# A slot table of an expert layer: its columns from a bf16 product and a minimum, one copy and one scaling moved to ScalarE, and its products issued a round sooner

## The diff under test

The column table is no longer made from a second table (`tmpQ`) summed by an f32 product. `bcM` holds each partition's number minus 256 in bf16; its product with `Pm` gives the row minus 256 for a filled slot and 0 for an empty one, and one operation adds 256 and takes the minimum with 128 to 135 (`vflt`). ScalarE multiplies `tmpP` by the first weight, where VectorE computed the marks a second time and multiplied them, and ScalarE copies the row list to `ordI`. VectorE takes the last group's variance at the head of round 9 rather than behind the tables. The product of `tmpP` moves from the end of the loop into round 10, ahead of the last group's `turn`; that of `iof` now stands ahead of the column product, and both stand ahead of `turn_max`. Fillers (`busy`) fall from 7 products to 5. The renaming of semaphores is left out.

```diff
@@ -136,11 +136,11 @@
         iof = at("iof", [128, NSLOT], F32)
         ioi = at("ioi", [128, NSLOT], I32)
         vint = at("vint", [128, NSLOT + 8], I32)
-        vneg = at("vneg", [128, NSLOT], F32, off[0] - 4 * (NSLOT + 8))
-        tmpQ = at("tmpQ", [128, NSLOT], F32, off[0] - 8 * NSLOT - 4 * 8)
+        vflt = at("vflt", [128, NSLOT], F32, off[0] - 4 * (NSLOT + 8))
         bcI = at("bcI", [128, 1], I32)
         bcF = at("bcF", [128, 1], F32)
         bcB = at("bcB", [128, 1], BF16)
+        bcM = at("bcM", [128, 1], BF16)
         etF = at("etF", [1, 32], F32)
         ST = at("ST", [128, 2, 8], F32)
         KC = at("KC", [128, 8], F32)
@@ -478,13 +478,16 @@
                     w.wait_ge(d_absw, 1)
                     mm(bank[6][:, 16:17], ones[:, :], S[:, 10:11]).then_inc(p_route, 1)
                 if n == 8:
-                    w.wait_ge(d_place, 3)
+                    w.wait_ge(d_place, 4)
                     mm(bank[6][0:1, 0:NSLOT], bcB[:, :], Pm[:, :]).then_inc(p_route, 1)
                 if n == 10:
                     w.wait_ge(d_parts, 2)
-                    w.wait_ge(d_ord, 1)
+                    w.wait_ge(a_ord, 1)
                     mm(bank[6][:, 18:20], ones[:, :], S[:, 46:48])
                     turn(bank[6][:, 384:512], tpos[:, :]).then_inc(p_route, 1)
+                    w.wait_ge(a_sel, 1)
+                    w.wait_ge(a_zg, 8)
+                    mm(bank[3][:, 0:NSLOT], ones[:, :], tmpP[:, :], True, False)
                 if n > 2 and n - 1 < 8:
                     hidden(n - 1)
                 i = n - 2
@@ -512,17 +515,14 @@
                     last.then_inc(p_rst, 1)
 
 
-            w.wait_ge(d_tab, 1)
+            w.wait_ge(d_sel, 1)
+            mm(bank[3][:, 0:NSLOT], ones[:, :], iof[:, :], False, True).then_inc(p_tab, 1)
             w.wait_ge(d_var, 8)
-            mm(bank[4][0:1, 0:NSLOT], ones[:, 0:1], tmpQ[:, :]).then_inc(p_tab, 1)
-            w.wait_ge(a_zg, 8)
-            w.wait_ge(d_sel, 2)
-            mm(bank[3][:, 0:NSLOT], ones[:, :], tmpP[:, :], True, False)
+            mm(bank[4][0:1, 0:NSLOT], bcM[:, :], Pm[:, :]).then_inc(p_tab, 1)
             turn_max(0, bank[5], S[:, 180:181])
             busy(1, bank[2], WbTh[:, :], xTh[:, 0, :])
             spread_max(0, bank[5])
-            mm(bank[3][:, 0:NSLOT], ones[:, :], iof[:, :], False, True).then_inc(p_tab, 1)
-            busy(6, bank[2], WbTh[:, :], xTh[:, 0, :])
+            busy(4, bank[2], WbTh[:, :], xTh[:, 0, :])
 
             def shared_up(n):
                 j, q, b = n // 4, n % 4, n % 2
@@ -532,7 +532,7 @@
                 if n >= 2:
                     w.wait_ge(a_sg, n - 1)
                 if n == 1:
-                    w.wait_ge(d_tab, 2)
+                    w.wait_ge(d_tab, 1)
                     w.wait_ge(a_tab, 1)
                 mm(BG[b], SHh[0][:, ws], x_half(0, j), True, False)
                 mm(BG[b], SHl[0][:, ws], x_half(0, j), False, False)
@@ -918,6 +918,8 @@
                     w.wait_ge(k_const, PART)
                     cp(bcF[:, :], bcI[:, :]).then_inc(d_place, 1)
                     cp(bcB[:, :], bcI[:, :]).then_inc(d_place, 1)
+                    w.wait_ge(d_place, 1)
+                    ts(bcM[:, :], bcF[:, :], 256.0, None, SUB).then_inc(d_place, 1)
                     after(n_tmp)
                     n_tmp = step(ts(tmpP[:, :], iof[:, :], S[:, 42:43], None, ALU.is_equal))
                     after(n_tmp)
@@ -927,14 +929,11 @@
                     n_ = step(tt(tsc[:, :], tpos[:, :], fwr[:, :], MUL))
                     w.wait_ge(d_rt, n_)
                     red(S[:, 47:48], tsc[:, :], ADD).then_inc(d_parts, 1)
-                    w.wait_ge(d_place, 3)
-                    ts(tmpP[:, :], iof[:, :], S[:, 42:43], S[:, 38:39], ALU.is_equal, MUL).then_inc(d_sel, 1)
                 if n == 9:
-                    w.wait_ge(d_sel, 1)
+                    variance(7)
+                    w.wait_ge(d_place, 4)
                     after(n_et)
                     ts(iof[:, :], iof[:, :], S[:, 43:44], S[:, 39:40], ALU.is_equal, MUL).then_inc(d_sel, 1)
-                    w.wait_ge(p_route, 3)
-                    cp(ordI[:, :], bank[6][0:1, 0:NSLOT]).then_inc(d_ord, 1)
                 if 2 <= n and n - 1 < 8:
                     hidden(n - 1)
                 if n == 2:
@@ -960,10 +959,8 @@
                     variance(n - 2)
                     scaled(n - 3)
                 else:
-                    variance(n - 2)
-                    if n == 9:
-                        w.wait_ge(k_tab, 1)
-                        stt(tmpQ[:, :], vneg[:, :], bcF[:, :], Pm[:, :], ADD, MUL).then_inc(d_tab, 1)
+                    if n == 8:
+                        variance(6)
                     scaled(n - 3)
                     largest_xn(n - 4)
                 if n == 4:
@@ -1023,8 +1020,9 @@
             e.reciprocal(S[:, 183:184], S[:, 182:183]).then_inc(d_inv, 1)
             w.wait_ge(d_rt, n_alpha)
             ts(S[:, 180:181], S[:, 182:183], S[:, 142:143], None, MUL).then_inc(d_sc, 1)
-            w.wait_ge(p_tab, 1)
-            tt(colI[:, :], bank[4][0:1, 0:NSLOT], vneg[0:1, :], SUB).then_inc(d_tab, 1)
+            w.wait_ge(p_tab, 2)
+            w.wait_ge(k_tab, 1)
+            stt(colI[:, :], bank[4][0:1, 0:NSLOT], 256.0, vflt[0:1, :], ADD, ALU.min).then_inc(d_tab, 1)
 
             def shared_hidden(n):
                 w.wait_ge(p_su, n + 1)
@@ -1373,6 +1372,11 @@
                     do(sq[:, i % 2, :], AZ, ACT.Square, bias=KC[:, 5:6]).then_inc(a_sq, 1)
                     w.wait_ge(d_rows, 1)
                     do(xnT[:, cols(i)], AZ, ACT.Identity, scale=S[:, 8:9], bias=KC[:, 6:7]).then_inc(a_zg, 1)
+                if n == 8:
+                    w.wait_ge(d_place, 4)
+                    do(tmpP[:, :], tmpP[:, :], ACT.Identity, scale=S[:, 38:39]).then_inc(a_sel, 1)
+                    w.wait_ge(p_route, 3)
+                    do(ordI[:, :], bank[6][0:1, 0:NSLOT]).then_inc(a_ord, 1)
                 for _ in range(SPLITS[n] if n >= 9 else 0):
                     b = split % 8
                     w.wait_ge(s_stg[b], 16 * (split // 8 + 1))
@@ -1411,7 +1415,7 @@
                 if j < 6:
                     round_xn(j + 2)
                 if j == 1:
-                    w.wait_ge(p_tab, 2)
+                    w.wait_ge(p_tab, 1)
                     do(Wt[:, :], bank[3][:, 0:NSLOT]).then_inc(a_tab, 1)
                 if 1 <= j < 9:
                     i = j - 1
@@ -1598,7 +1602,7 @@
                 if n == 0:
 
                     w.wait_ge(k_const, PLACES)
-                    ts(vneg[:, :], vint[:, 0:NSLOT], -1.0, 0.0).then_inc(k_tab, 1)
+                    ts(vflt[:, :], vint[:, 0:NSLOT], 1.0, 0.0).then_inc(k_tab, 1)
                 for _ in range(SPLITS[n]):
                     hi, lo = ((wst[:, split % WRING, 0, :], wst[:, split % WRING, 1, :]) if split < NG else
                               (SHh[split - NG][:, :], SHl[split - NG][:, :]) if split < NR - 1 else (SD[:, 0, :], SD[:, 1, :]))
```

More of the change, by code:

```diff
@@ L206, in program @@
             sem(n) for n in ("d_xl", "d_wt", "d_rows", "d_hid", "d_var", "d_xn", "d_mx1"))
-        d_rt, d_w2, d_hot, d_absw, d_place, d_parts, d_tern, d_ord, d_et = (
-            sem(n) for n in ("d_rt", "d_w2", "d_hot", "d_absw", "d_place", "d_parts", "d_tern", "d_ord", "d_et"))
-        k_tab, d_tab, p_tab, d_sel, a_tab = sem("k_tab"), sem("d_tab"), sem("p_tab"), sem("d_sel"), sem("a_tab")
+        d_rt, d_w2, d_hot, d_absw, d_place, d_parts, d_tern, a_ord, d_et = (
+            sem(n) for n in ("d_rt", "d_w2", "d_hot", "d_absw", "d_place", "d_parts", "d_tern", "a_ord", "d_et"))
+        k_tab, d_tab, p_tab, d_sel, a_tab, a_sel = sem("k_tab"), sem("d_tab"), sem("p_tab"), sem("d_sel"), sem("a_tab"), sem("a_sel")
         k_whi, k_wlo, k_rst = sem("k_whi"), sem("k_wlo"), sem("k_rst")
```

## The computation

```python
def _L0_ffn_ref(x, weight, gamma, beta):
    mu = jnp.mean(x, axis=-1, keepdims=True)
    var = jnp.mean(jnp.square(x - mu), axis=-1, keepdims=True)
    xn = (x - mu) * jax.lax.rsqrt(var + EPS) * gamma + beta
    xq = _fake_quant_act(xn)            # scale = max|xn| / 127 over all of xn
    wq = _ternary_quant_weight(weight)
    return jnp.einsum('bsi,oi->bso', xq, wq)

def _L1_cond_ref(x, router_logits, skill_gate, skill_up, skill_down, shared_gate, shared_up, shared_down):
    rw = jax.nn.softmax(router_logits.astype(jnp.float32), axis=-1)
    w, sel = jax.lax.top_k(rw, TOP_K)   # two experts for each row of the batch
    w = w / w.sum(axis=-1, keepdims=True)
    dense_w = jnp.zeros((B, E), x.dtype).at[jnp.arange(B)[:, None], sel].add(w)
    # out[b] = sum over experts e of dense_w[b, e] * mlp_e(x[b]), plus the shared mlp
    ...

x = x + _L0_ffn_ref(_L0_cond_ref(x, cond_8, ...), ...)
x = x + _L1_ffn_ref(_L1_cond_ref(x, cond_8, ...), ...)
```

## The kernel as it stood

| what | value |
| --- | --- |
| time, median of 3 runs | 390.87 us (390.05 to 392.49) |
| the profiled execution: time, span of the trace | 391.34 us, 389.6 us |
| mean granted TensorE clock | 0.943 of full |
| busy TensorE, VectorE, ScalarE, GpSimd | 87%, 86%, 66%, 59% |
| chain that ended last, by engine | PE 63%, DVE 14%, POOL 8%, issue 6%, DMA 5%, ACT 3% |

### Profiler output for the unedited kernel

The page is one execution under the profiler, slowest core; times in us unless marked ns, Lnnn a source line. Parts: engine busy times, 40 slices in busy tenths (PEclk is TensorE's granted clock), DMA queues, the critical chain, the costliest instruction groups (busy, mean ns, idle before and its releaser), DMA issues.

```text
span 389.6 us, 6162 instructions
## 1 busy us (share of the span) xinstructions
PE 340.3 (87%) x1725; PEld 280.6 (72%) x1725; DVE 334.5 (86%) x698; ACT 256.2 (66%) x335; POOL 230.8 (59%) x409
## 2 busy tenths in 40 slices
PE   7998798989999999999999999999999991006997
PEld 6775445758898998989898887888678660003897
DVE  4599979985999999989999989866789699979894
ACT  3455578846566566565765654565577899999760
POOL 3787793987457393745556112332187599993551
PEclk8999969999999999999999999999999996555999
DMA  5997979945353352533432002400000000000022
GB/s 150 355 371 236 314 252 311 358 155 215 110 181 143 119 209 109 167 158 116 177 142 108 1 3 71 147 0 2 1 0 3 0 0 1 0 0 1 2 110 108
DMA packets 20276, 47.77 MB, mean 123 GB/s; under 512 B 3216, under 2 KB 9360, under 8 KB 17680
## 3 DMA queue, kind: packets, MB, share of 16 engines
q1 hardware_dynamic: 18768, 47.16, 34.6%
q10 hardware_dynamic: 1472, 0.20, 0.3%
HBM read 33.10 MB, written 12.58 MB: 117 GB/s over the span
## 4 chain that ended last, share of the span: by engine, by line
PE 63%; DVE 14%; POOL 8%; issue 6%; DMA 5%; ACT 3%; POOLq 1%; DVEq 0%; SPq 0%; ACTq 0%
PE ps L398 62%; DMA C<-C 3%; POOL G L1702 2%; DVE S L773 2%; POOL t L1564 2%; POOL G L1564 2%; DVE unread L1285 2%; PE ps L395 2%; DMA wbr<-in_L_cond_W_base_dram 1%; DVE C L770 1%; POOL t_i L1564 1%; DVE Hl L764 1%; DVE xnT L764 1%; DVE xTl L764 1%; DVE hs L764 1%
## 5 line engine op out<-in xcount | busy, mean ns | idle before, releaser
L1651 POOL CAST xg<-XT 128x64 fp32r x264 | 79.4, 349 | 55.4 <-DVE Hl L764 25.3
L398 PE MATMUL ps<-xg,Wr 128*128 128x384 f32 (+1 forms) x480 | 98.5, 353 | 1.4 <-POOL xg L1651 1.0
L398 PEld LDWEIGHTS ps<-xg,Wr 128*128 128x128 f32 x480 | 85.8, 188 | 8.6 <-POOL xg L1651 1.4
L1328 ACT ACTIVATE Hh<-HbS 128x512 fp32r<-128x512 f32 (+2 forms) x72 | 56.6, 786 | 45.7 <-DVE HbS L764 45.5
L764 DVE TENSOR_TENSOR HbS<-Gb,ps 128x512 f32<-128x512 f32 (+2 forms) x72 | 63.3, 879 | 21.0 <-PE ps L398 18.5
L1328 ACT ACTIVATE Gb<-ps 128x512 f32<-128x512 f32 (+2 forms) x72 | 54.2, 753 | 28.2 <-PE ps L398 26.5
L764 DVE TENSOR_TENSOR Hl<-HbS,Hh 128x768 fp32r<-128x768 f32 (+2 forms) x57 | 55.3, 970 | 2.1 <-ACT Hh L1328 1.8
L770 DVE SCALAR_TENSOR_TENSOR C<-ps,Wt,C 128x32 f32 x264 | 52.5, 279 | 2.7 <-PE ps L398 2.4
L1567 POOL TENSOR_TENSOR Hl<-HbS,Hh 128x512 fp32r<-128x512 f32 x15 | 19.4, 1292 | 48.3 <-ACT Hh L1328 48.3
L398 PE MATMUL ps<-XT,SHh 128*128 128x512 f32 x128 | 45.6, 398 | 0.6 <-DVE HbS L764 0.4
L398 PE MATMUL ps<-Hh,WT 128*128 128x384 f32 (+1 forms) x160 | 37.3, 355 | 0.0
(11 more groups left out here) (221 smaller groups left out, 673.9 us busy)
## 6 DMA issues: line engine op xcount, KB each, us to landing
Wr<-wscr SPq DMA_DIRECT2D x20, 1024.0 KB, 4.9
wscr<-wst SPq DMA_DIRECT2D x16, 512.0 KB, 4.6
stg<-n_L_cond_skill_gate_dram SPq DMA_DIRECT2D x8, 256.0 KB, 5.9
stg<-in_L_cond_skill_up_dram SPq DMA_DIRECT2D x8, 256.0 KB, 5.9
wdr<-n_L_cond_skill_down_dram SPq DMA_DIRECT2D x8, 256.0 KB, 5.9
xscr<-X SPq DMA_DIRECT2D x8, 256.0 KB, 6.9
X<-xscr SPq DMA_DIRECT2D x8, 256.0 KB, 4.6
out_dram<-X SPq DMA_DIRECT2D x7, 256.0 KB, 2.0
```

The costliest lines, as they stand in the source:

```text
L398: return e.matmul(o_, l, r, start=start, stop=stop, skip_group_check=True)
L1328: return e.activation(o_, i_, func, **kw)
L1651: last = e.tensor_copy(xg[:, i % XR, :, T * s:T * s + T].rearrange("p a t -> p a t"), XT[:, :, :, bass.ds(regs[s - a_], 1)].rearrange("p a ...
```

## Timing with the edit

About level: a run takes 0.49% less time than it did.

The changed kernel took 388.37 us (median, 387.25 to 389.21) against 390.62 us for the kernel before beside it: a ratio of 0.9951, 95% interval 0.9931 to 0.9971. By the ratio that is 1.9 us less, where 1.4 us had been forecast; the time lies inside the predicted range, near its lower end. Two later comparisons put a measure beside it: the changed kernel again gave 0.9977 (0.9958 to 0.9995), and the kernel before, compared with itself, gave 0.9976 (0.9958 to 0.9993). So whole times do not settle differences of 1 us here, and the explanation goes by stretches of the traces.

A forecast was written before the change was run, and what follows sets the result against it. One chain ending the first stage (VectorE's tables, last variance, power, turn, maximum) was taken to set the time. Gains of 0.5 + 1.0 us, less 0.1 for ScalarE, made 1.4 us: 389.5 us, 8 chances in 10 between 388.2 and 391.0.

The forecast's parts named there:

- The power starts 1.3 us sooner: GpSimd's power, end of first stage: starts at about 47.6 instead of 48.92, with tables off VectorE and variance first.
- The maximum follows the last group's variance, power and turn: End of first stage: one chain, VectorE's tables, last variance, GpSimd's power, TensorE's turn, then the maximum, sets the time.
- The head start is partly spent, 0.5 us is left at the turn: Last turn on TensorE: tmpP's product (1.07 us) now precedes it, so it starts near 49.9 instead of 50.39.
- The chain loses its wait for the tail's products, about 1.0 us: Before the maximum's turn: iof and bf16 products replace two f32 ones and end before VectorE has the maximum.
- 0.1 us for ScalarE's casts and table load: End of first stage: 0.1 us taken off the gain because ScalarE's own casts and table load then come close.
- Up to 2 us are gained if the fuller queue keeps the clock at full: TensorE's clock from 48.6: up to 2 us gained at full, only about 0.6 us if it stays at 0.50.
- What is gained should reach the end nearly whole: Later stages are untouched and start from the first stage's maximum, so its gain should carry through to the end.

The follow-up runs named there:

- VectorE's relief alone: Kernel before, with ScalarE scaling the first table and copying the row list, and VectorE taking the last group's variance ahead of the tables; ratio 1.0005.
- fillers alone: Kernel before with seven extra products, results unused, in TensorE's two gaps ahead of the last group's turn; ratio 1.0005.
- the fillers alone: Changed kernel with more fillers around the maximum: five ahead of its turn, twelve in place of four behind the spread; ratio 0.9954.

## Review

### Why the prediction was right, and where it was not

The main cause of the shorter time: the first stage ends 2.3 us sooner (14.76 to 12.48 us between ScalarE's square of group 6, the last but one, and its first rounding). The maximum comes 1.44 us sooner, because VectorE's tables no longer stand ahead of its scaling of group 6, and TensorE is free when the maximum comes, which is worth another 1.0 us. Some 1.3 us of this are given back between the first rounding and the experts' first product, mostly because GpSimd's weight splits did not move up as far. The traces leave 1.0 us (44.29 to 43.3 us over both stretches). The ratios of two comparisons are worth 1.9 and 0.9 us, where identical code measured against itself also differed by 0.9.

- **"The power starts 1.3 us sooner": right.** It started 5.94 us behind the square, not 7.20. With the two operations moved to ScalarE and the variance first, and nothing else changed, the last turn came 1.47 us sooner.
- **"The maximum follows the last group's variance, power and turn": failed.** In all eleven traces the maximum ends 4.43 to 4.46 us behind the start of VectorE's scaling of group 6. ScalarE's beta step of that group, three weight splits and the last group's beta step stand between the two. With the new column table alone the last turn came 0.40 us sooner, but that scaling and the maximum 0.62. With VectorE relieved alone the turn came 1.47 us sooner, but the scaling 0.84 and the maximum 0.83. In the whole change all three moved by some 1.45 us, so its own traces do not tell the paths apart.
- **"The head start is partly spent, 0.5 us is left at the turn": failed.** The turn gained 1.45 us. A turn at 49.9 us puts the start of the moved product, of 1.07 us, near 48.8; counted from the same square it began at 48.0. The two route products ahead of it no longer waited for the row list, and at full clock they took 0.28 and 0.31 us, not 0.56 and 0.45. The moved product (0.97 us) ran beside GpSimd's power and ended with it, 46.77 against 46.68 us.
- **"The chain loses its wait for the tail's products, about 1.0 us": right.** The maximum's turn started 1.06 us behind the maximum before and 0.06 after. The new column table alone brought that wait to 0.08 us, VectorE's relief alone and fillers alone each to 0.06. So no one of them is needed for it, and their gains do not add up.
- **"0.1 us for ScalarE's casts and table load": near.** From the maximum's turn to the rounding went 1.76 us instead of 1.60: the table load, which now ends behind the scale, cost 0.3 us, and the turn itself ran 0.15 us shorter at full clock.
- **"Up to 2 us are gained if the fuller queue keeps the clock at full": the condition held, but the clock gave little.** It stayed at 1.00 to about 52.4 us, past the end of the stage, and the last turn took 0.65 us instead of 1.12, yet the maximum did not come sooner for it: it ended 3.44 us behind the start of that turn, 3.43 before. With fillers added to the kernel before, which kept the clock at 1.00, the stage fell by 0.83 us and the next one was 1.3 us longer. In the changed kernel the fall moved into the second stage, where keeping it away with fillers saved 0.4 us.
- **"What is gained should reach the end nearly whole": failed.** The second stage took 30.8 us against 29.5. The GpSimd splits start behind the power, whose end moved up by 1.5 us, while the first rounding moved up by 2.3. So VectorE's first two casts ran into them: 2.95 us together instead of 2.10, and the first residual sum came 3.70 us behind the first rounding instead of 2.87. With fillers keeping the clock at 1.00 and GpSimd's last two splits cut to 32 of 512 columns, that sum came at 2.76 and the stage took 29.4 us, against 3.76 and 30.4 with the fillers alone. The rest of what is given back, 0.4 us, is the clock's.

The misses offset one another: 0.95 us too little at the turn, which stands for the maximum's own move, against 1.3 us for the second stage. The forecast of 1.4 us lies near the 1.0 us that the traces leave for this reason, not because each term was right. The first comparison's full 1.9 us is not explained by the stretches; the remainder is of the size of the difference between identical kernels.

What stays open is how the parts share the gain in whole time. The run that undid VectorE's part alone gave 389.08 us, as much as the changed kernel's 389.10 in its second comparison, and its profile had an early fall of the clock. The two halves of the change, each put into the kernel before alone, reached 42.7 and 42.8 us over both stretches, lower than the whole change at 43.3. Their first residual sum came earlier behind the rounding (2.66 and 3.09 us, not 3.70), and the clock was back at 1.00 in their second stage. These are single profiles.

### What to carry to other kernels

When a serial step ends a stage sooner, list every engine's work that runs across that end, and see how far each moves up: here the GpSimd splits moved 1.5 us and the rounding 2.3, and the difference came back as stalled casts. Before a path is taken for the one that sets a value, look at the order of work on each engine along it: here the last group's step on ScalarE stood behind splits, and those behind the step of the group before. Count a moved product's start at the clock of its new place. Measure a gain of this size from an instruction ahead of the change to one behind it, for the time from the start of the span to the same instruction alone differed by up to 2.2 us from run to run.

### What the runs showed of the hardware

- VectorE's casts of `xnT` to `qT` (f32 to bf16, 128x512) took 0.41 us at the least and up to 1.5 us while GpSimd worked on a `tensor_tensor`, and ended just behind it. The Trainium skill, page "SBUF — State Buffer", section "Who interferes with whom", says that a VectorE operation in a 2-port mode and a GpSimd operation exclude each other for a whole instruction: "the other **fully blocks** (not throttle)". The trace agrees: the casts end 0.2 to 0.3 us behind GpSimd's operation.
- It goes the other way too: GpSimd's power on 128x4 took 1.42 us where VectorE's 0.70 us table operation with two inputs had begun 0.15 us ahead of it, and 1.01 with that operation taken out. In the changed kernel it took 1.22 us, beside the 0.52 us table `iof`.
- The granted clock of TensorE had fallen to 0.50 by about 48.7 us in the kernel before, behind an idle gap of 0.83 us and within one of 1.0 us. Filling the second gap and the one behind it put off the fall to the second stage, at about 59 us.
- An early fall, from about 37.8 to 48.0 us, went with an execution of 392.3 us against a median of 389.1. With VectorE's relief alone, four of twelve executions were as long, at a mean clock of 0.930; with the first product put back at the end, two of twelve; of 87 executions of the kernel before taken beside these runs, four. So few do not show that the moved product guards against it.
